# Where GpSimd adds the per-channel shift to the eight pieces of an image: in the attention stage or in the filter stage

## The edit

The pieces 2 to 7 get their addition inside the filter of the next turn: GpSimd adds to pieces 2 and 3 in steps 3 and 5, to 4 and 5 in steps 11 and 13, to 6 and 7 in steps 19 and 21, each time right behind its own small sum for that step. A new semaphore `xm` counts these additions; TensorE waits for it before it reads a new piece (one piece every four steps), and GpSimd before it gathers columns from two pieces. Pieces 0 and 1 get theirs in attention tiles 30 and 31. Ahead of the loop GpSimd adds to piece 0 and DVE to piece 1 only. The waits for the pieces' loads go to the queue's own engine at the end of the turn.

```diff
@@ tensor(), filter steps
                     if n:
                         e.wait_ge(t1, n)
+                    if n > 4 and n % 4 == 0:
+                        e.wait_ge(xm, n // 4 - 1)
                     for i in range(2):
                         x = XH[n // 4][:, 2 * (n % 4) + i, :]
@@ gpsimd()
             def gather(b):
                 if b:
                     e.wait_ge(ru_ps, b)
+                    e.wait_ge(xm, 2 * b)
@@ gpsimd(), filter steps
                     e.tensor_tensor(T1M[b % 2][:, o:o + 2, :], T1[n % 2][:, 0, :, 128:133], T1[n % 2][:, 1, :, 128:133],
                                     ALU.add).then_inc(tm, 1)
+                    if o in (6, 10) and b < 3:
+                        add_median(e, 2 * b + 2 + o // 10).then_inc(xm, 1)
                     if o == 14 and b < 3:
                         gather(b + 1)
@@ gpsimd(), attention tiles
-                    if w == 9 and t in ADDS:
-                        for k in ADDS[t]:
-                            e.wait_ge(in_xh[k], 16)
-                            add_median(e, k)
+                    if w == 9 and t in (NT - 2, NT - 1):
+                        e.wait_ge(in_xh[t - NT + 2], 16)
+                        add_median(e, t - NT + 2)
@@ sync(), end of the turn
             load_next(e, it, 1)
+            for k in range(2, 8):
+                e.wait_ge(in_xh[k], 16)
             e.wait_ge(in_xc[0], 32)
@@ first_vector()
-            for k in range(4, 8):
-                e.wait_ge(in_xh[k], 16)
-                add_median(e, k)
+            e.wait_ge(in_xh[1], 16)
+            add_median(e, 1)
@@ first_gpsimd()
-            for k in range(4):
-                e.wait_ge(in_xh[k], 16)
-                add_median(e, k)
+            e.wait_ge(in_xh[0], 16)
+            add_median(e, 0)
```

More of the change, by code:

```diff
@@ L59 @@
 SIGNALS = (
-    "up_ps t1 tm yw_ps yr dn_ps vt tr_ps vv vr z_ps zz xr ru_ps rt rw_ps ry rd_ps rb mw_ps my mb mv_ps mq mz_ps mzz zcl zst0 zst1 zst2 zst3 zad "
+    "up_ps xm t1 tm yw_ps yr dn_ps vt tr_ps vv vr z_ps zz xr ru_ps rt rw_ps ry rd_ps rb mw_ps my mb mv_ps mq mz_ps mzz zcl zst0 zst1 zst2 zst3 zad "
     "md_v md_max md_p md_cv md_ca md_r md_fs md_g md_lift md_ends md_raise md_ta md_tb md_got md_mm md_row md_end "
@@ L159, in program @@
         RS = [W[:, 1536 + 512 * i:2048 + 512 * i] for i in range(2)]
-        (up_ps, t1, tm, yw_ps, yr, dn_ps, vt, tr_ps, vv, vr, z_ps, zz, xr, ru_ps, rt, rw_ps, ry, rd_ps, rb,
+        (up_ps, xm, t1, tm, yw_ps, yr, dn_ps, vt, tr_ps, vv, vr, z_ps, zz, xr, ru_ps, rt, rw_ps, ry, rd_ps, rb,
          mw_ps, my, mb, mv_ps, mq, mz_ps, mzz, zcl, zst0, zst1, zst2, zst3, zad,
@@ L396, in add_median @@
         def add_median(e, k):
-            e.tensor_tensor(XH[k], XH[k], sB[:, 8 * k:8 * k + 8].unsqueeze(2).to_broadcast([128, 8, 128]), ALU.add)
+            return e.tensor_tensor(XH[k], XH[k], sB[:, 8 * k:8 * k + 8].unsqueeze(2).to_broadcast([128, 8, 128]), ALU.add)
         def load_unit(e, u, a=0, b=24):
```

## The program it belongs to

```python
# x: (16, 64, 128, 128) float32
q_in = jnp.quantile(x.reshape(B, C, -1), 0.5, axis=-1)       # median of each channel
x = x + jax.nn.relu(-q_in)[:, :, None, None]                 # <- the addition that is moved
y = upfirdn2d(x, lpf, up=2, padding=6, gain=4.0)             # 7 taps, both directions
y = jnp.maximum(y, 0.0)
y = upfirdn2d(y, lpf, down=2)                                # the filter stage
# layer 1, on y: FFT, gate, inverse FFT, query, keys and values (two strided convolutions),
# softmax attention with 320 keys, projection, + y
```

## The kernel as it stood

| what | value |
|---|---|
| time, median of 3 | 11078.33 us (11071.28 to 11083.63) |
| the profiled execution | 11074.85 us, span 11073.5 us |
| PE busy | 9980.4 us (90%) |
| DVE busy | 8648.7 us (78%) |
| ACT busy | 7156.8 us (65%) |
| POOL busy | 5870.6 us (53%) |
| the add to one piece (L397) on POOL | 132 times, median 1.894 us |
| the same on DVE | 4 times, median 2.910 us |

### Its profile

How to read it: one execution, slowest core, us unless ns; L and a number is a source line. 1 busy time by engine, 2 the same in 40 slices (tenths; PEclk the granted TensorE clock), 3 DMA queues, 4 the chain that set the end, 5 groups by cost and what they waited for, 6 DMA issues and landing times. The chain is left out here.

```text
span 11073.5 us, 198462 instructions
## 1 busy us (share of the span) xinstructions
PE 9980.4 (90%) x68713; PEld 4898.6 (44%) x68713; DVE 8648.7 (78%) x14529; ACT 7156.8 (65%) x12301; POOL 5870.6 (53%) x10577
## 2 busy tenths in 40 slices
PE   1998998989989899899989989899898998989989
PEld 1534535344353543535335353453534435354353
DVE  7877778877778777778777787777787777877777
ACT  5756666666666756667566675666667566675665
POOL 2374463745637365472754737446374553736547
PEclk9999999999999999999999999999999999999999
DMA  2031231312314032140322303123131331413214
GB/s 64 25 77 50 55 89 29 78 39 64 80 32 89 26 74 71 38 91 35 72 56 49 96 21 79 48 58 87 32 79 36 66 79 32 89 33 71 67 41 104
DMA packets 330611, 664.69 MB, mean 60 GB/s; under 512 B 95624, under 2 KB 241160, under 8 KB 308048
## 3 DMA queue, kind: packets, MB, share of 16 engines
q1 hardware_dynamic: 329552, 651.29, 24.7%
HBM read 232.53 MB, written 71.30 MB: 27 GB/s over the span
## 5 line engine op out<-in xcount | busy, mean ns | idle before, releaser
L1328 ACT ACTIVATE R<-ps 128x512 f32<-128x512 f32 x5120 | 2876.0, 593 | 1480.6 <-PE ps L816 1040.6
L1104 DVE TENSOR_REDUCE R<-ps 128x2 f32<-128x640 f32 x3840 | 3031.9, 818 | 757.6 <-PE ps L795 709.0
L269 ACT ACTIVATE R<-R,st 128x1475 bf16<-128x1475 f32 (+2 forms) x1326 | 2014.6, 1519 | 440.3 <-DVE st L343 415.0
L332 DVE TENSOR_SCALAR_CACHE_REDUCE R<-R,st 128x1255 bf16<-128x1255 f32 (+2 forms) x1326 | 2014.9, 1520 | 19.5 <-DVE st L343 0.2
L795 PE MATMUL ps<-KST,R 96*128 96x320 bf16 x7680 | 1703.0, 303 | 42.5 <-DMA R<-R 25.9
L841 PE MATMUL ps<-R 128*32 128x512 f32 x12288 | 1671.3, 617 | 0.0
L816 PE MATMUL ps<-R,KST 104*128 104x512 bf16 x4096 | 1599.3, 393 | 37.4 <-DMA R<-Wk 28.6
L1425 POOL TENSOR_TENSOR R<-R 128x256 f32<-128x256 f32 x1440 | 1054.6, 732 | 115.3
L1429 POOL TENSOR_TENSOR R<-R 128x256 f32<-128x256 f32 x1440 | 1046.9, 727 | 120.1
L795 PEld LDWEIGHTS ps<-KST,R 96*128 96x128 bf16 x7680 | 711.3, 99 | 759.0 <-DVE R L1104 283.0
L816 PEld LDWEIGHTS ps<-R,KST 104*128 104x128 bf16 x4096 | 396.9, 97 | 1083.6 <-ACT R L1328 748.6
(11 more groups left out here) (226 smaller groups left out, 19694.3 us busy)
## 6 DMA issues: line engine op xcount, KB each, us to landing
R<-R SPq DMA_DIRECT2D x3072, 64.0 KB, 2.4
R<-xh_in SPq DMA_DIRECT2D x136, 512.0 KB, 4.4
out_dram<-Z SPq DMA_DIRECT2D x68, 1024.0 KB, 3.9
R<-Wk SPq DMA_DIRECT2D x960, 64.0 KB, 2.0
Wk<-Wk SPq DMA_DIRECT2D x960, 64.0 KB, 2.0
R<-xa_in SPq DMA_DIRECT2D x36, 1024.0 KB, 10.0
R<-xb_in SPq DMA_DIRECT2D x36, 1024.0 KB, 11.7
R<-sr_in SPq DMA_DIRECT2D x32, 1024.0 KB, 5.0
```

The source lines that it names most:

```text
L269: e.activation(junka[:, 2047:2048] if k == LONE else junka[:, 0:o2 - o1], xc[:, o1:o2], ACT.Sign, bias=mid, scale=-1.0, accum_out=ca[i]).t ...
L332: e.tensor_scalar(junk[:, 0:o1 - o0], xc[:, o0:o1], mid, None, ALU.is_le, ALU.add, accum_out=cv[i]).then_inc(md_cv, 1)
L1104: e.tensor_reduce(MX[(4 * u + s4) % 2][:, blk_, h0:h0 + 2], ps[:, 2 + 2 * bq:4 + 2 * bq, 0:320], axis=AX.X, op=ALU.max).then_inc(mx, 1)
L1328: e.activation(PB[:, t % 2, w, :], ps[:, w % 2, :], ACT.Exp).then_inc(ex, 1)
```

## On the chip

Change in run time: -0.27%.

The change takes the kernel from 11077.33 us to 11048.11 us (medians of 11 runs each; 11070.83 to 11083.63 and 11040.10 to 11054.81). The ratio is 0.9973, with a 95% interval of 0.9964 to 0.9983: some 0.27% faster. The profiled execution after took 11048.25 us, its span is 11046.9 us.

What follows compares the result with a forecast made beforehand. In the attention DVE and PE hand tiles to each other, with GpSimd beside them, late after an add. 11078 - 37 - 7 + 16 = 11050 us, stated as 11052; range 11030 to 11080.

Steps and rivals of the forecast that it cites:

- main term: Attention: six adds leave each image, each costing 0.39 us by holding DVE's L1076; 2.3 us an image, 37 us saved.
- three smaller terms: Filter: 16 us lost; ahead of the loop: 7 us saved once; last two attention tiles: no cost for the adds that stay.
- the filter's price: Filter: adds hold DVE's small L336 at two of six adds; 1.0 us an image, 16 us lost.
- The holds: Filter: GpSimd adds hold DVE's small L336 as L1076 is held, at two of six adds, up to 1.25 us lost.
- the gap right behind the first hold: Filter: an idle gap of DVE was to absorb most of the first hold's loss, leaving 1.0 us an image.
- the two adds that stay: Last two attention tiles: these adds were to cost nothing, as no L1076 is left there to be held.
- The head: Ahead of the loop: DVE keeps one of four adds, GpSimd likewise; 7 us saved once, as reductions may wait for their load.
- 37 and 7 against 16: Whole kernel, in us: 37 saved in the attention and 7 ahead of the loop, 16 lost in the filter.

## Review

### Why the prediction was right, and which of its steps missed

**The forecast** was 11052 us within 11030 to 11080, more likely faster than not; 11048.11 us was measured, against 11077.33 us before. Its main term was right; three smaller terms were off. The filter was charged 14.6 us too much, and 13.8 us lost in the last attention tiles were not foreseen; that these two nearly cancel, and the total came within 4 us, is luck.

**The main cause: an add at the end of an attention tile made GpSimd late, and a late GpSimd held a 128x16 operation of DVE that TensorE waits for.** GpSimd has 1.31 us of idle time in such a tile and the add takes 1.89 us. Its normalising chain then starts 0.6 us late in the tile, and one of its two-input operations starts 0.1 us ahead of DVE's subtraction that splits the maxima. That subtraction took 0.66 us instead of 0.18. TensorE then waited 0.21 us longer for it and 0.19 us longer for the maxima that DVE takes behind it, and the tile took 9.28 us instead of 8.88. I had priced this at 6 x 0.39 x 16 = 37 us; the eleven tiles from Z addition 15 to 26 fell by 38.2 us over 16 turns (1601.7 to 1563.5), and with nothing changed but those six adds left out by 37.3 us. With the adds kept in the attention but cut into halves of 1.04 us, which fit into the 1.31 us, the tiles also took 8.88 us and the kernel 11044.19 us, as fast as with the adds moved to the filter (ratio to before 0.9969, 0.9958 to 0.998, against 0.9973). So not the filter, and not less work for GpSimd, brought the gain: what counts is that the chain starts on time.

The Trainium skill, page "SBUF — State Buffer", section "SBUF: two separate sides", says that DVE and GpSimd share one pair of ports by an exclusive lock, and that a DVE operation with two SBUF inputs has to wait until a running GpSimd operation is over. The traces agree: GpSimd's operation ran from 879.45 to 880.17 us and DVE's, begun at 879.55 us, ended at 880.21. DVE's addition with one input in PSUM (L1125) kept its 0.41 to 0.44 us beside GpSimd's chain.

**Step that missed: the filter's price.** The prediction had the adds in the filter hold DVE's 128x1 minimum at two steps and charged 1.0 us an image, 16 us in all. The holds came as foreseen, 1.10 and 1.26 us instead of 0.15, but nothing of them reached the end: the filters sum to 2498.1 us against 2496.7, of which 0.8 us is the first turn's, and with the adds left out altogether to 2497.8 us. The mistake was to take an engine busy 84% of the stretch (131.2 of 155.9 us before) as one whose delays nearly all pass on. DVE waits for TensorE once in each median round, before it reduces the counts, and that wait shrank from 1.34 to 0.60 us. I had counted only the gap right behind the first hold (0.62 us) and had not looked up to the end of the round.

**Missed altogether: the add put into attention tile 30.** The prediction said that the two adds that stay cost nothing, as no DVE subtraction is left to be held. But the last tiles are bound by GpSimd's normalising chain itself: ahead of the projection in the tile from Z addition 28 to 29, TensorE waited 2.06 us for it before, in the turn looked at. In the kernel before, this chain starts 0.13 us behind Z addition 28 in every turn. With the add in front of it GpSimd needs some 9.46 us from one chain to the next, and the tile in between lasts 8.47 to 11.6 us, the longer the lower TensorE's granted clock is in it (mean 0.84 in the shortest, 0.53 in the longest). So the chain was 0.36 us late in four turns, 0.73 to 0.99 us late in six, and on time in the six turns whose tile was longer than the 9.46 us. A chain 0.36 us late made the tile from Z addition 28 to 29 0.36 us longer; one 0.73 or 0.99 us late made it 1.25 or 1.5 us longer, as part of that tile then also passed at the lower clock. On average it grew from 8.47 to 9.09 us, 10.0 us over 16 turns. With that add moved one tile on, behind the last chain, the tile took 8.56 us; with no add in that tile and the pair in the last one, 8.52 us. Over Z additions 26 to 31, the two profiled kernels with an add in tile 30 took 581.3 and 579.2 us, the four without one 559.9 to 567.5 us. How the other 3.8 us lost in this stretch, and 1.9 us behind the last addition, come about is not shown.

**The head: right in kind, off in size.** Three adds fewer on either engine ahead of the loop were to save about 7 us. They saved 3.7 us, since DVE then idles 4.23 us until the load of the next image lands. The prediction named that load and then gave it too little.

Put together: 38.2 us won in the middle of the attention and 3.7 us at the head, 13.8 us given back in the last tiles, 1.4 us in the filter, 1.9 us at the end; the other stretches make up the rest to the 26.6 us between the two spans. The prediction had 37 and 7 against 16.

### What to carry to other kernels

When work is moved onto an engine that is "only 53% busy", compare its length with the idle time of that engine in the very tile, 1.31 us here: 1.04 us were free, 1.89 us cost 0.39 us each time, though nothing waited for the add itself. Take the shortest tile, too: in front of the last chain the idle time was 0.93 to 3.94 us, by the clock in the tile before, and an add of 1.89 us made that chain late in ten turns of 16. Often cutting the work into pieces below that gap does as much as moving it to another stage. And before a delay is charged in a loop, follow it to the next place where the delayed engine waits for another: 2 us of holds an image vanished in the filter at such a wait, while an add in the last tiles, where the chain of that very engine ends the stage, was paid.

### What the runs showed of the hardware

Giving the same adds to DVE and GpSimd at once made them take turns. Before the change both began four adds at about 229 to 230 us and took 10.82 us (DVE) and 11.03 us (GpSimd) for them, and all eight were done at 241.1 us, 12.1 us after the first began. One add takes GpSimd 1.89 us where no two-input DVE operation runs beside it. After the change the one add on each shows DVE's part: GpSimd ran from 229.41 to 231.94 us and DVE from 230.70 to 233.02, the last 1.08 us of it after GpSimd had ended. Taking this as an estimate of DVE's add alone, four of each, one after the other, are 4 x 1.89 + 4 x 1.08 = 11.9 us, near the 12.1 us measured; two independent engines would need 4 x 1.89 = 7.6 us. The Trainium skill, page "GPSIMD Engine Reference", section "8. Key points", names the same conflict: GpSimd's ports to SBUF are shared with DVE's two-input operations. The traces agree. Against that, in the kernel after DVE's counts (1.50 to 1.52 us, one input) and its copies from PSUM (0.67 to 0.69 us) beside a GpSimd add kept their lengths. GpSimd's one add at the head took 2.53 us instead of 1.89 although DVE's add began later; a cast on DVE ran beside its start (229.36 to 230.18 us), and whether that held it is not shown.

The kernels' runs scatter more than the differences between some of them: 20 us for the one with both adds in the last tile. The middle of the attention repeats to 0.02 us a tile in all six traces where the adds are the same, so the scatter is not there. It is where TensorE's granted clock falls to its lower level in some turns and not in others: in the tile from Z addition 2 to 3, in the tiles from 26 on, and in the stretch between filter and attention. In the trace with both adds in the last tile, the tile from Z addition 2 to 3 lasts 10.9 to 12.0 us in the 13 turns with a granted clock of 1.00 (a spread for which the clock is no reason), 13.3 us in one with 0.87, and 15.2 and 15.3 us in two with 0.78. Of the same kernel, the runs near 11027 us have a mean granted clock of 0.957 and the one of 11046.62 us has 0.955. So a difference of a few us between two kernels is better read from tiles at one clock than from the total. What decides in which turns the clock falls is not shown.
